# Stacking q and k as two f32r parts in 32-row slots instead of three bf16 parts in 64-row slots

### What does this kernel compute?

```python
q = (x @ wq.T).reshape(B, T, H, hd)          # B, T, H, hd = 8, 512, 16, 8; k and v likewise
q, k = rope(rms(q)), rope(rms(k))            # rms: g_rms * t * rsqrt(mean(t*t) + 1e-5)
scores = einsum('bhtd,bhsd->bhts', qh, kh) / sqrt(hd) + 1.0
attn = softmax(scores);  y = einsum('bhts,bhsd->bhtd', attn, vh) @ wproj.T
x = x + layernorm(y)                         # then router, gates, 8 experts, second residual
```

### Which lines change?

The slot shrinks from 64 to 32 columns, six parts of 8 columns to three. A slot holds q as (high, low, high) and k as (high, high, low) in f32r; the product q-low by k-low is left out. Four heads fill 128 columns, so one transpose gives a group of four; a bank holds either the q side or the k side of a group, where it held both sides of a pair. The scores read 32 rows of `QK` for each head instead of 64. The number of banks filled and copied stays the same.

```diff
-SLOT = 64
-PARTS = 6
+SLOT = 32
+PARTS = 3
...
-        ident_bf = sb("ident_bf", [P, P], BF16)
...
-        stack = sb("stack", [P, NT, 2, HEADS, SLOT], BF16)
-        QK = sb("QK", [P, NP, 2, T], BF16)
+        stack = sb("stack", [P, NT, 2, HEADS, SLOT], F32R)
+        QK = sb("QK", [P, NG, 2, T], F32R)
...
-        SIDE = {0: ["XT", "P2", "P3"], 1: ["Y0", "Y1", "QKV0"], 2: ["Y2", "Y3", "QKV1"], 3: ["YN", "QKV2"],
-                4: ["Z", "QKV3"], 5: ["P4"], 6: ["P5"], 7: ["P6"], 9: ["P7"], 12: ["X2T"], 13: ["RT"],
-                14: ["N0", "N1"]}
+        SIDE = {0: ["XT", "P1q", "P1k"], 1: ["Y0", "Y1", "QKV0"], 2: ["Y2", "Y3", "QKV1"], 3: ["YN", "QKV2"],
+                4: ["Z", "QKV3"], 5: ["P2q"], 6: ["P2k"], 7: ["P3q"], 9: ["P3k"], 12: ["X2T"], 13: ["RT"],
+                14: ["N0q", "N0k"]}
...
                 for a in range(2):
-                    rows = slice(SLOT * a, SLOT * (a + 1))
-                    mm = pe.matmul(S[half % 2][:, a * T:(a + 1) * T], QK[rows, pair, 1, i * P:(i + 1) * P],
-                                   QK[rows, pair, 0, :], start=True, stop=True)
+                    rows = slice(SLOT * (2 * c + a), SLOT * (2 * c + a + 1))
+                    mm = pe.matmul(S[half % 2][:, a * T:(a + 1) * T], QK[rows, g, 1, i * P:(i + 1) * P],
+                                   QK[rows, g, 0, :], start=True, stop=True)
...
-                    for s in range(2):
-                        for j in range(NT):
-                            src = stack[:, j, s, 2 * pair:2 * pair + 2, :].rearrange("p h c -> p (h c)")
-                            mm = pe.transpose(bf[:, s, j * P:(j + 1) * P], src, ident_bf[:])
+                    for j in range(NT):
+                        src = stack[:, j, s, 4 * g:4 * g + 4, :].rearrange("p h c -> p (h c)").bitcast(F32)
+                        mm = pe.transpose(bank[:, j * P:(j + 1) * P], src, ident[:])
...
                         elif has_next:
-                            jobs.read(pe, f"N{c}")
+                            if c == 0:
+                                jobs.read(pe, "N0q")
+                                jobs.read(pe, "N0k")
                             scores(b + 1, 0, c)
...
-            pool.did(gp.memset(stack[:], 0.0))
+            pool.did(gp.memset(stack[:].bitcast(F32), 0.0))
...
-                jobs.freed(ve.tensor_copy(QK[:, pair].rearrange("p s t -> p (s t)"), jobs.bank(job)[:].bitcast(BF16)),
-                           job)
+                jobs.freed(ve.tensor_copy(QK[:, g, s], jobs.bank(job)[:]), job)
...
-                for k in range(2):
-                    for s in range(2):
-                        vec.wait(ve, done[s])
-                        vec.did(ve.tensor_copy(part_slots(s, slots[s][k][0]), val[s]))
-                        done[s] = vec.mark()
-                        yield
-                    for s in range(2):
-
-                        rest = val[s] if k == 0 else part_slots(s, slots[s][2][0])
-                        vec.wait(ve, done[s])
-                        vec.did(ve.tensor_tensor(rest, val[s], part_slots(s, slots[s][k][0]), ALU.subtract))
-                        done[s] = vec.mark()
-                        yield
-                copies = [(s, k, slot) for k in range(2) for s in range(2) for slot in slots[s][k][1:]]
-                for s, k, slot in copies:
-                    ins = ve.tensor_copy(part_slots(s, slot), part_slots(s, slots[s][k][0]))
+                val = rot_a[:].rearrange("p j (s h d) -> p (j s) h d", s=2, d=HD)
+                high = stack[:].rearrange("p j s h c -> p (j s) h c")[:, :, :, 0:HD]
+                vec.did(ve.tensor_scalar(high, val, 1.0, None, ALU.mult))
+                at = vec.mark()
+                yield
+                vec.wait(ve, at)
+                for s, low in ((0, 1), (1, 2)):
+                    part = rot_a[:, :, s * C:(s + 1) * C].rearrange("p j (h d) -> p j h d", d=HD)
+                    ve.tensor_tensor(part_slots(s, low), part, part_slots(s, 0).bitcast(F32), ALU.subtract)
+                    yield
+                for s, again in ((0, 2), (1, 1)):
+                    ins = ve.tensor_scalar(part_slots(s, again), part_slots(s, 0).bitcast(F32), 1.0, None, ALU.mult)
                 ins.then_inc(stack_ready, 1)
```

More of the change, by code:

```diff
@@ L40 @@
 NEWTON_STEPS = 3
-VEC_BEFORE, VEC_FIRST, VEC_STEPS = 52, 27, 51
+VEC_BEFORE, VEC_FIRST, VEC_STEPS = 44, 20, 44
 POOL_BEFORE, POOL_FIRST, POOL_STEPS = 8, 4, 4
@@ L46 @@
 NEWTON_WAITS = 4 * NEWTON_STEPS
-MAX_TAIL = 4
+MAX_TAIL = 6
 SAFE_GAIN_SQUARED = 25.0
@@ L203, in attention @@
         take_max = sb("take_max", [P, 1], I32)
-        QK_max = sb("QK_max", [P, 2, T], BF16)
-        pair_max = sb("pair_max", [P, 2, NT])
+        QK_max = sb("QK_max", [P, 2, T], F32R)
+        group_max = sb("group_max", [P, 4, NT])
         minus_max = sb("minus_max", [P, NT, HEADS])
@@ L233, in attention @@
         squares_read = sem("squares_read")
-        max_pair_full = sem("max_pair_full")
-        max_pair_out = sem("max_pair_out")
+        max_side_full = sem("max_side_full")
+        max_side_out = sem("max_side_out")
         max_scores = sem("max_scores")
@@ L239, in attention @@
         max_vec = Progress(sem("max_vec_steps"))
-        SIDE = {0: ["XT", "P2", "P3"], 1: ["Y0", "Y1", "QKV0"], 2: ["Y2", "Y3", "QKV1"], 3: ["YN", "QKV2"],
-                4: ["Z", "QKV3"], 5: ["P4"], 6: ["P5"], 7: ["P6"], 9: ["P7"], 12: ["X2T"], 13: ["RT"],
-                14: ["N0", "N1"]}
+        SIDE = {0: ["XT", "P1q", "P1k"], 1: ["Y0", "Y1", "QKV0"], 2: ["Y2", "Y3", "QKV1"], 3: ["YN", "QKV2"],
+                4: ["Z", "QKV3"], 5: ["P2q"], 6: ["P2k"], 7: ["P3q"], 9: ["P3k"], 12: ["X2T"], 13: ["RT"],
+                14: ["N0q", "N0k"]}
         SUMS_AT = (7, 9, 14)
         LAST = {"Y0", "Y1", "Y2", "Y3", "YN", "Z", "X2T", "RT"}
-        NEXT = {"XT", "QKV0", "QKV1", "QKV2", "QKV3", "N0", "N1"}
+        NEXT = {"XT", "QKV0", "QKV1", "QKV2", "QKV3", "N0q", "N0k"}
         GATES = {"CW0": (0, 4), "CW1": (4, B - 1), "CW2": (B - 1, B)}
@@ L257, in attention @@
         BEFORE = [job for job in ALL if job in NEXT]
-        SIDE_END = {0: ["P2", "P3"], 1: ["Y0", "Y1"], 2: ["Y2", "Y3"], 3: ["YN"], 4: ["Z"], 5: ["P4"], 6: ["P5"],
-                    7: ["P6"], 8: ["P7"], 11: ["X2T"], 12: ["RT"], 15: ["CW0", "CW1"]}
+        SIDE_END = {0: ["P1q", "P1k"], 1: ["Y0", "Y1"], 2: ["Y2", "Y3"], 3: ["YN"], 4: ["Z"], 5: ["P2q"], 6: ["P2k"],
+                    7: ["P3q"], 8: ["P3k"], 11: ["X2T"], 12: ["RT"], 15: ["CW0", "CW1"]}
         FIRST_ROW = [job for job in ALL if job not in LAST]
@@ L367, in scores @@
                 g, i = n // NT, n % NT
-                pair = 2 * g + c
                 half = 2 * n + c
@@ L405, in side @@
                 elif job[0] in "PN":
-                    pair = int(job[1])
+                    g, s = int(job[1]), "qk".index(job[2])
                     pe.wait_ge(stack_ready, b + (1 if job[0] == "P" else 2))
                     jobs.free(pe, job)
-                    bf = bank[:].bitcast(BF16).rearrange("p (s t) -> p s t", s=2)
-                    for s in range(2):
-                        for j in range(NT):
-                            src = stack[:, j, s, 2 * pair:2 * pair + 2, :].rearrange("p h c -> p (h c)")
-                            mm = pe.transpose(bf[:, s, j * P:(j + 1) * P], src, ident_bf[:])
+                    for j in range(NT):
+                        src = stack[:, j, s, 4 * g:4 * g + 4, :].rearrange("p h c -> p (h c)").bitcast(F32)
+                        mm = pe.transpose(bank[:, j * P:(j + 1) * P], src, ident[:])
                 elif job[0] == "Y" and job != "YN":
@@ L455, in row_maxima @@
                 with pe.If(needs_max > 0):
-                    with pe.Fori(0, NP) as pair:
+                    for g in range(NG):
                         pe.wait_ge(stack_ready, b + 2)
[L458 to L461, removed]
+                        jobs.free(pe, "N0q")
+                        jobs.free(pe, "N0k")
+                        done = (b + 1) * NG + g
                         for s in range(2):
+                            if s == 1:
+                                pe.wait_ge(max_side_out, 2 * done + 1)
                             for j in range(NT):
[L464 to L469, removed]
+                                src = stack[:, j, s, 4 * g:4 * g + 4, :].rearrange("p h c -> p (h c)").bitcast(F32)
+                                mm = pe.transpose(M[0][:, j * P:(j + 1) * P], src, ident[:])
+                            mm.then_inc(max_side_full, 1)
+                        pe.wait_ge(max_side_out, 2 * done + 2)
+                        for k in range(4 * NT):
                             a, j = k // NT, k % NT
                             if k >= 1:
-                                pe.wait_ge(max_taken, done * 2 * NT + k)
+                                pe.wait_ge(max_taken, done * 4 * NT + k)
                             rows = slice(SLOT * a, SLOT * a + MAX_AT)
@@ L482, in body @@
```

(88 more changed lines are left out.)

### What did one profiled run look like?

The page is one execution under the profiler, slowest core; times in us unless marked ns, Lnnn a source line. Parts: engine busy times, 40 slices in busy tenths (PEclk is TensorE's granted clock), DMA queues, the critical chain, the costliest instruction groups (busy, mean ns, idle before and its releaser), DMA issues. The chain is left out here.

```text
span 984.2 us, 16545 instructions
## 1 busy us (share of the span) xinstructions
PE 884.4 (90%) x4803; PEld 557.9 (57%) x4803; DVE 707.4 (72%) x1645; ACT 613.5 (62%) x945; POOL 213.5 (22%) x287
## 2 busy tenths in 40 slices
PE   2499998999999998698899999999999999999991
PEld 1224333333333335576677777777777777777760
DVE  7864867768586755597677777777777777777882
ACT  2298888879798895345545555555555555555662
POOL 7233030311303001111111111111111111111665
PEclk9599999999999999899999999999999999999995
DMA  5000000000000002510530330410401502300001
GB/s 165 1 1 1 1 0 0 0 0 0 0 0 0 1 1 51 87 18 1 100 72 1 52 66 0 71 46 10 87 21 23 94 0 36 49 0 1 22 22 43
DMA packets 49105, 28.17 MB, mean 29 GB/s; under 512 B 1328, under 2 KB 47024, under 8 KB 49072
## 3 DMA queue, kind: packets, MB, share of 16 engines
q1 hardware_dynamic: 49072, 27.77, 14.4%
HBM read 25.54 MB, written 2.23 MB: 28 GB/s over the span
## 5 line engine op out<-in xcount | busy, mean ns | idle before, releaser
L1272 ACT ACTIVATE act_g<-gate 128x512 f32<-128x512 f32 x256 | 153.0, 598 | 259.1 <-PE up L1208 258.9
L522 ACT ACTIVATE probs<-scores 128x1024 f32<-128x1024 f32 x256 | 252.4, 1029 | 44.5 <-PE scores L375 42.8
L1340 DVE TENSOR_TENSOR h<-act_g,up 128x512 f32<-128x512 f32 x256 | 175.8, 687 | 138.6 <-ACT act_g L1272 137.9
L1347 DVE TENSOR_TENSOR h_lo<-h,h_hi 128x512 fp32r<-128x512 f32 x256 | 202.4, 791 | 0.0
L1445 POOL TENSOR_TENSOR acc<-acc,term 128x512 f32<-128x512 f32 (+1 forms) x56 | 75.2, 1342 | 435.2 <-DVE term L1361 435.2
L1279 ACT ACTIVATE h_hi<-h 128x512 fp32r<-128x512 f32 x256 | 159.9, 625 | 6.0 <-DVE h L1340 6.0
L389 PE MATMUL pv<-probs,V 128*32 128x512 f32 x1024 | 137.5, 609 | 0.0
L1222 PE MATMUL down<-h_lo,w_hi 128*128 128x512 f32 x256 | 108.5, 424 | 15.8 <-DVE h_lo L1347 14.9
L375 PE MATMUL scores<-QK 64*128 64x512 bf16 x512 | 100.3, 389 | 11.2 <-ACT probs L522 8.7
L375 PEld LDWEIGHTS scores<-QK 64*128 64x128 bf16 x512 | 25.1, 92 | 150.3 <-ACT probs L522 91.0
L1222 PE MATMUL down<-h_hi,w_hi 128*128 128x512 f32 x256 | 102.9, 402 | 2.7 <-ACT h_hi L1279 2.7
(11 more groups left out here) (126 smaller groups left out, 1125.0 us busy)
## 6 DMA issues: line engine op xcount, KB each, us to landing
cwb<-expert_weights SPq DMA_DIRECT2D x6, 2048.0 KB, 29.2
cwb<-expert_weights SPq DMA_DIRECT2D x2, 1792.0 KB, 35.3
x_all<-in_x SPq DMA_DIRECT2D x8, 256.0 KB, 4.2
raw_w<-in_w_gate SPq DMA_DIRECT2D x8, 256.0 KB, 28.3
raw_w<-in_w_up SPq DMA_DIRECT2D x8, 256.0 KB, 11.1
raw_w<-in_w_down SPq DMA_DIRECT2D x8, 256.0 KB, 10.4
out<-res SPq DMA_DIRECT2D x8, 256.0 KB, 2.3
cwb<-expert_weights SPq DMA_DIRECT2D x2, 256.0 KB, 7.5
```

Source lines behind the costliest of these rows:

```text
L522: act.activation(probs[:, n % 2, c * 2 * T:(c + 1) * 2 * T], S[half % 2][:], ACT.Exp, bias=1.0, scale=SCALE).then_inc(probs_ready, 1)
L1272: act.activation(act_g[:, j % 2], G[j % 2][:], ACT.Silu).then_inc(silu_done, 1)
L1340: ve.tensor_tensor(h[:, j], act_g[:, j % 2], U[j % 2][:], ALU.mult).then_inc(h_done, 1)
L1347: ve.tensor_tensor(h_lo[:, j], h[:, j], h_hi[:, j].bitcast(F32), ALU.subtract).then_inc(lo_done, 1)
```

### What were the times without the change?

| | |
|---|---|
| time, median of 3 runs (lowest to highest) | 988.57 us (986.52 to 990.6) |
| profiled execution, its own time | 987.57 us |
| its span in the profile | 984.2 us |
| TensorE matmuls, busy | 884.4 us (90%) |
| VectorE busy | 707.4 us (72%) |
| ScalarE busy | 613.5 us (62%) |
| GpSimd busy | 213.5 us (22%) |
| mean granted TensorE clock | 0.972 of full |

### What was expected?

In the first stage the in-order TensorE queue was taken to limit steps with side jobs, ScalarE's exponentials the others. Gains of 13 us less 6.5 for weight loads gave about 7 us net, 982 us; range 970 to 997.

### What happened to the run time?

The edit cost 1.5% of the run time.

The kernel after took 1002.62 us, median of 4 runs (1000.63 to 1004.81), against 987.82 us for the kernel before on the same chip: a ratio of 1.0147, 95% interval 1.0113 to 1.0180. It is 14.8 us slower. The profiled execution has a span of 998.8 us, 14.6 more than the 984.2 of before.

A forecast was written before the change was run, and what follows sets the result against it.

The forecast's parts named there:

- the weight load in front of the scores: First stage, TensorE: f32r loads add 0.1 us per score pair, up to 14 us back; 6 to 7 us counted.
- in the other steps ScalarE hides it: First stage: outside some nine TensorE-limited steps, ScalarE covers the 0.1 us load cost, so only half of 14 us counts.
- the shorter split: VectorE, each batch row: 6.1 us falls to about 3.0; 8 us gained at seven handovers, 3.1 before the first scores.
- The shorter clear: At the start: clearing the stack, 6.92 us, halves with the element count; 2 us gained.
- The strongest way to slower: Scores: f32r matmuls in two 32-row slots don't run side by side, some 29 us; with loads fully exposed, near 1015 us.
- Four f32 transposes: TensorE, first stage: transposes halve in number but cost about twice as much each; no gain.
- the copies out of PSUM: First stage: they move the same bytes as before; no gain.
- the milder way: First stage: only the loads exposed and less of the handover regained; the kernel ends near 993 us.

### Why was the prediction wrong?

The forecast was 982 us, 6 us faster, with a range of 970 to 997; the change made the kernel 14.8 us slower, 1002.62 us.

**The main cause is the weight load in front of the scores.** The change feeds the scores with f32r operands instead of bf16. Each weight load takes 181 to 182 ns instead of 92, and it isn't hidden: the job behind a pair of scores starts 0.43 us after it instead of 0.32. With the scores' operands alone put back to bf16 (q and k rounded), and all else of the change kept, the kernel took 978.8 us instead of 1002.6. The load was 91 ns again, with the same 32 rows. The reverse holds too: f32r operands alone, in the kernel before, gave 183 ns loads, 0.43 us and, in a single run, 1017.4 us, where slower copies out of PSUM are in that time as well. Both edits change the streamed operand together with the stationary one; that the load is the part that grew is read from its record, 0.09 us longer of the pair's 0.11.

The Trainium skill, "TensorE: Matmul & The Clock Gate", section "Weight-path perf modes — Fast Weight Load (FWL) and DoubleRow", says that the fast load is on for 128 weights of a type other than FP32. It doesn't name f32r. The trace agrees in kind, if f32r counts as FP32 there: 91 to 92 ns for bf16 at 32 and at 64 rows, 181 to 183 ns for f32r at both. That this load is what makes the difference, no run shows.

**The failed step is the size of this term, and under it the overlap: "in the other steps ScalarE hides it".** The prediction saw the load and its 0.1 us a pair. It took nine steps of sixteen as limited by TensorE, came to at most 14 us, and then counted half of that, 6 to 7 us, without a row for the half. It measured 23.8 us, more than the 14 it took as the most. Where it sits can be read by placing the steady rows of four kernels side by side: before, before with the shorter split alone, after with bf16 scores, and after. The spans are between the starts of ScalarE's copies of the qkv and V tiles, in us:

| part of a row | before | before, short split | after, bf16 scores | after |
|---|---|---|---|---|
| first to second qkv copy | 3.81 | 3.82 | 3.81 | 4.03 |
| second to third | 3.12 | 3.12 | 3.12 | 3.34 |
| third to fourth | 3.13 | 3.13 | 3.13 | 3.34 |
| fourth to first V copy (steps 4 to 7) | 5.31 | 5.31 | 5.34 | 5.78 |
| first to second V copy (7 to 9) | 4.51 | 4.51 | 4.50 | 4.89 |
| second to third (9 to 14) | 10.61 | 10.61 | 10.61 | 11.20 |
| third to fourth (14 to 0: the handover) | 6.77 | 5.54 | 5.46 | 5.96 |
| fourth V copy to first qkv copy (0 to 1) | 5.60 | 5.61 | 6.21 | 6.19 |
| whole row | 42.87 | 41.64 | 42.18 | 44.73 |

From the third column to the last, the type alone adds 2.55 us a row. At 0.21 us a step that is twelve full steps, not nine. ScalarE didn't hide it in the others. In steps 7 to 9 it had been idle for only 0.05 us of 4.51, and they still paid the full 0.2 us each; in steps 9 to 14 it had been idle for 0.10 of 10.61, and they paid 0.12 each. In the kernel after its idle time there is 0.44 and 0.55 us. TensorE and ScalarE hand two score banks to and fro, so a later pair of scores makes the exponential later, and that makes the next pair later; this chain is read from the order of work and the waits, and wasn't tested by itself. ScalarE's waits for scores went from 57 to 99 in number and from 42.8 to 61.0 us, and with bf16 scores they were 63 and 41.3. Eight rows of 2.55 us are 20.4 us. The last scores of the kernel after started 22.4 us behind those of the one with bf16 scores (387.5 against 365.1), and both had started at the same 35.1 us.

**The gains were sized right in sum.** The prediction gave the shorter split 11 us (8 at seven handovers, 3.1 at the start). In the kernel before, leaving out 2.8 of the 3.2 us of it saved 10.7 us. The table's first and second columns show it at the handover: 6.77 us became 5.54. That is 1.2 us where the prediction took 1.1, but the first of the seven handovers had no such wait and gained nothing, and at the start only 1.4 us of a lead of 2.7 were left one row later, since the clock rose from half to full at 44.6 us in both kernels and the sooner start put more of the first row before that. So the sum came out right from shares that weren't forecast so, which is in part luck. The shorter clear was put at 2 us and saved 2.9 by itself. 13.6 us together, against 13 forecast.

**Not all of the gain arrived.** 14.8 = 23.8 - 13.6 + 4.6, and the 4.6 are a remainder for which the prediction had no term: the kernel after with bf16 scores took 978.8 us (976.8 to 982.8), where the kernel before less both gains would have 974.4. The traces place it, against the kernel before with the shorter split. The second row took 44.0 us instead of 41.6, with TensorE at half clock for 3.4 us of it, and each of the next four rows some 0.55 more, since the span from the last V copy to the first qkv copy is 6.2 us instead of 5.6. These are 4.5 us.

In that span VectorE copies the transposed x out of PSUM. With bf16 scores in the kernel after, the copy began 1.2 us after its transposes had started, though VectorE had been idle for over 2 us; in the kernel before it began 0.69 us after them. In the kernel after it was 0.8 to 1.1 us, and with the skipped row-maxima branch left out 0.69 in every steady row. The change writes that branch out for four groups where there was a loop, so the branch has a part in this delay; leaving it out also made the second row of the kernel after 2.0 us shorter. But it saved 2.9 us of the kernel after, within the spread of its runs, and 3.0 us of the one before, and in a steady row 0.15 and 0.19. So how much of the remainder is the branch stays open.

The Trainium skill, "Runtime: NRT & Kernel Launch", section "Instruction fetch mechanics", says that a taken branch whose target is outside the fetched pages forces a fetch by DMA before the engine goes on. The trace shows instruction packets with the written-out branch, 23 between 130 and 340 us, against 1 without it and 3 in the kernel before, which skips a branch too, written as a loop. That a certain gap is such a fetch isn't shown.

**What was said of the other parts held.** Four f32 transposes took 0.66 us where eight bf16 ones took 0.62, and the copies out of PSUM took 0.69 us as before. The strongest way to slower, two f32r matmuls of 32 rows that don't run side by side, didn't come about: a pair of 0.497 us records filled 0.50 us. Of the milder way, the loads exposed and less of the handover regained, the first half is what happened; at the handover 1.3 us a row were regained. Its 993 us were 10 us too low, since it too had the loads at 14 us at most, where 23.8 were measured.

### What carries over to other kernels?

When operands go from bf16 to a four-byte type, price the stationary side by itself: most of what changed here was the load's record, 0.09 of 0.11 us at each of 256 pairs. Ask of each load what ran ahead of it, and don't discount it in steps where another engine looks full: where two engines passed two buffers to and fro here, TensorE's delay reached ScalarE even in steps that ScalarE had all but filled. Gains at a handover and losses in every step are best told apart with one part alone in the kernel before, and the new kernel with one part undone. Here the new layout with bf16 scores, which round q and k and so are no replacement, took 9.2 us less than the kernel before.

### What did the runs show of the hardware that wasn't expected?

The same kind of f32r weight load was exposed in one stage and hidden in the other. In the expert stage of the kernel before, loads of 188 ns stood beside 1,674 matmuls in 400 us, 0.24 us each, which leaves no room for an exposed load. In front of the scores, loads of 181 to 182 ns made the pair's slot 0.43 us instead of 0.32. The scores use 32 or 64 rows and stand between jobs of another shape, the experts' matmuls all use the full array; which of these differences decides wasn't tried.

Clearing the same bytes as f32 zeros took 3.51 us instead of 6.92 as bf16 zeros, so GpSimd's clear went by elements here. VectorE's small steps beside it were slowed much less: the scaling of a 128x4 tile at 5.0 us took 1.06 us instead of 2.70.

Twice TensorE's clock fell to half for 3.4 us in an otherwise full stretch, right at a short gap of TensorE: in the kernel after at 120.4 us (a gap of 0.50 us) and in the one with bf16 scores at 113.7 us (0.74 us). The two levels are 2.4 GHz and 1.2 GHz. The kernel before had a longer gap in its second row, 1.35 us up to 118.4 us, and kept the full clock, so the gap alone doesn't decide; what does stays open.
